# Two-layer attention kernel: another order of the score steps and maximum tiles of a group, and later slots for small work

## The diff under test

Three tables of constants change: the order of the steps in a group, the order of the maximum tiles, and slots of small work. No instruction is added, and the same tiles are computed with the same shapes. The last score step of a group is now one without a causal mask.

```diff
-STEPS = [(0, j) for j in (0, 3, 1, 2)] + [(1, j) for j in (0, 7, 1, 6, 2, 5, 3, 4)]
+STEPS = [(0, j) for j in (0, 1, 2, 3)] + [(1, j) for j in (2, 4, 1, 0, 7, 6, 5, 3)]
...
-PIECES = [(0, 0), (4, 0), (1, 0), (5, 0), (2, 0), (6, 0), (4, 1), (7, 0), (5, 1), (3, 0), (6, 1), (7, 1)]
+PIECES = [(4, 1), (7, 1), (6, 1), (3, 0), (0, 0), (7, 0), (2, 0), (4, 0), (1, 0), (5, 0), (5, 1), (6, 0)]
...
-SMALL_WORK = {(0, 10): ("o", 2), (0, 20): ("o", 3), (3, 20): ("o", 0), (3, 22): ("o", 1)}
+SMALL_WORK = {(0, 12): ("o", 2), (0, 21): ("o", 3), (3, 20): ("o", 0), (3, 22): ("o", 1)}
...
-TURN_SLOT, BACK_SLOT, HIGH_SLOT = 11, 13, 15
+TURN_SLOT, BACK_SLOT, HIGH_SLOT = 11, 15, 16
 NEXT_HALF = 8
```

## The computation

```python
for layer in (0, 1):
    xn = layernorm(x)
    q, k, v = split_heads(xn @ Wqkv)          # layer 0: ternary weights, layer 1: with bias
    scores = einsum('bhqd,bhkd->bhqk', q, k) / 4
    scores = where(causal, scores, lowest)
    attn = softmax(scores, axis=-1)
    s = merge_heads(einsum('bhqk,bhkd->bhqd', attn, v)) @ Wo
    g = silu(ffn(xn))                         # the gate
    x = x + s * g
```

## Baseline

| | before |
|---|---|
| median of 3 runs | 1732.63 us (1728.71 to 1734.99) |
| the profiled execution, its own time | 1739.11 us |
| its span in the trace | 1737.4 us |
| TensorE matmul busy | 1552.4 us (89%) |
| VectorE busy | 1283.3 us (74%) |
| ScalarE busy | 943.8 us (54%) |
| GpSimd busy | 480.1 us (28%) |
| chain that ended last | TensorE 65%, VectorE 19%, issue 7%, ScalarE 4%, DMA 3% |

### Profiler output for the unedited kernel

The page is one execution under the profiler, slowest core; times in us unless marked ns, Lnnn a source line. Parts: engine busy times, 40 slices in busy tenths (PEclk is TensorE's granted clock), DMA queues, the critical chain, the costliest instruction groups (busy, mean ns, idle before and its releaser), DMA issues.

```text
span 1737.4 us, 51731 instructions
## 1 busy us (share of the span) xinstructions
PE 1552.4 (89%) x22438; PEld 969.1 (56%) x22438; DVE 1283.3 (74%) x1923; ACT 943.8 (54%) x1354; POOL 480.1 (28%) x647
## 2 busy tenths in 40 slices
PE   4989898999999999888999999777899999999986
PEld 3867674444445444336788888565444444444443
DVE  6656635888887887747888888686687887887861
ACT  4645443666666666674444444330566566666574
POOL 1534341224324324341000000000233433333324
PEclk9999897999999999999999999887899999999998
DMA  3377620423423414104122221424531431522301
GB/s 113 128 159 173 155 97 29 99 69 94 103 59 95 113 48 132 51 23 137 39 74 74 74 74 62 83 70 85 88 95 41 132 83 44 137 74 56 97 3 50
DMA packets 119971, 148.18 MB, mean 85 GB/s; under 512 B 10720, under 2 KB 92768, under 8 KB 119392
## 3 DMA queue, kind: packets, MB, share of 16 engines
q1 hardware_dynamic: 119744, 144.88, 32.0%
HBM read 93.19 MB, written 50.86 MB: 83 GB/s over the span
## 4 chain that ended last, share of the span: by engine, by line
PE 65%; DVE 19%; issue 7%; ACT 4%; DMA 3%; SPq 1%; POOL 1%; POOLq 0%; DVEq 0%; ACTq 0%
PE ps_two L1509 12%; PE ps_ring L1487 12%; PE ps_ring L805 11%; DVE max_in L1312 11%; PE ps_ring L1440 10%; PE ps_two L842 8%; PE ps_ring L816 4%; PE ps_two L1397 3%; PE ps_ring L1445 2%; ACT a_probs L1283 2%; PE ps_ring L827 2%; DMA a_stack<-in_ones 1%; DVE a_turned L1352 1%; SPq L1079 1%; DVE f_xn L222 1%
## 5 line engine op out<-in xcount | busy, mean ns | idle before, releaser
L1312 DVE TENSOR_REDUCE max_in<-ps_ring 128x2 f32<-128x1024 f32 (+3 forms) x768 | 725.9, 952 | 228.9 <-PE ps_ring L1445 168.1
L1283 ACT ACTIVATE a_probs<-ps_ring 128x1024 f32<-128x1024 f32 (+3 forms) x768 | 605.2, 809 | 354.6 <-PE ps_ring L1487 353.4
L1440 PE MATMUL ps_ring<-a_stack 96*32 96x512 bf16 (+4 forms) x5736 | 400.8, 331 | 50.9 <-DVE max_in L1312 18.0
L1487 PE MATMUL ps_ring<-a_stack 99*32 99x512 bf16 (+3 forms) x6144 | 399.6, 332 | 48.9 <-DVE max_in L1312 34.2
L1509 PE MATMUL ps_two<-a_probs,a_v 128*17 128x512 f32 (+3 forms) x3072 | 323.7, 490 | 10.9 <-DVE a_turned L1352 4.5
L1440 PEld LDWEIGHTS ps_ring<-a_stack 96*32 96x32 bf16 (+1 forms) x5736 | 153.3, 97 | 287.9 <-issue 121.9
L1216 POOL TENSOR_SCALAR_AFFINE_SELECT a_probs<-a_probs 128x512 f32<-128x512 f32 x256 | 163.8, 640 | 529.4 <-ACT a_probs L1283 529.4
L805 PE MATMUL ps_ring<-f_xT,f_up 128*128 128x512 f32 (+1 forms) x1152 | 295.1, 408 | 11.0 <-DVE f_xT L636 4.4
L805 PEld LDWEIGHTS ps_ring<-f_xT,f_up 128*128 128x128 f32 (+1 forms) x1152 | 217.7, 192 | 67.3 <-DVE f_hid L655 6.5
L1487 PEld LDWEIGHTS ps_ring<-a_stack 99*32 99x32 bf16 x6144 | 117.2, 95 | 175.2 <-DVE max_in L1312 133.8
L842 PE MATMUL ps_two<-f_down,f_hT 128*128 128x256 f32 (+1 forms) x1152 | 161.9, 296 | 24.0 <-DVE f_hT L476 19.7
(11 more groups left out here) (102 smaller groups left out, 1325.8 us busy)
## 6 DMA issues: line engine op xcount, KB each, us to landing
a_stack<-qk_parts SPq DMA_DIRECT2D x384, 128.0 KB
qk_parts<-f_parts SPq DMA_DIRECT2D x32, 768.0 KB, 5.9
values<-f_v_out SPq DMA_DIRECT2D x16, 544.0 KB, 4.3
a_v<-values SPq DMA_DIRECT2D x64, 136.0 KB, 2.4
gate<-f_g_out SPq DMA_DIRECT2D x16, 512.0 KB, 3.0
a_g_in<-gate SPq DMA_DIRECT2D x32, 256.0 KB, 4.0
f_x_in<-in_x SPq DMA_DIRECT2D x8, 512.0 KB, 4.4
a_x_old<-in_x SPq DMA_DIRECT2D x16, 256.0 KB, 2.9
```

What stands on the lines that cost most here:

```text
L1283: nc.scalar.activation(probs[:, at:at + 2, 0:w], ps_ring[:, scores_ring(no), :, 0:w], ACT.Exp).then_inc(exp_done, 1)
L1312: nc.vector.tensor_reduce(max_in[:, gn % 2, piece, 2 * p:2 * p + 2, i], ps_ring[:, max_ring(no), :, 0:w], AX.X, ALU.max).then_inc(max_take ...
L1440: ins = nc.tensor.matmul(out[c:c + strip, e, 0:w], q_stack[g][0:PRODUCTS, head, i * P + c:i * P + c + strip], k_stack[g][0:PRODUCTS, head, ...
L1487: ins = nc.tensor.matmul(ps_ring[c:c + VW, scores_ring(no), e, 0:w], k_stack[g][0:PRODUCTS + MAXROWS, head, j * P + c:j * P + c + VW], q_s ...
```

## A guess before measuring

No engine full, TensorE and VectorE alternately holding the slot: their larger needs per pair fall from 28.8 to 27.8 us a group, 1.1 with projections, 35 us over 32 groups. Half counted, about 18 us, gave 1715 us (1690 to 1744).

## Measured

Faster: a run takes 2.7% less time than it did.

The changed kernel took 1684.71 us (median of 4 runs, 1682.78 to 1686.72) beside 1733.40 us for the kernel before (four runs, one more than in the first table): a ratio of 0.973, 95% interval 0.9709 to 0.9751, or 48.7 us less. Its profiled execution took 1685.27 us, with a span of 1683.6 us.

What follows compares the result with a forecast made beforehand.

Steps and rivals of the forecast that it cites:

- one partner for TensorE: In each pair of slots, TensorE and VectorE take turns at holding the slot; light TensorE pairs met heavy VectorE ones.
- The sum falls by 1.0 us a group, with the projections by 1.1: Larger engine need per pair of slots, summed over a group: 28.8 to 27.8 us; projections' new slots perhaps 0.1 us more.
- the prediction's prices: TensorE: 0.44 us for 512 score columns, 0.86 for weighing 512; VectorE: 1.21 per wide maximum, 0.42 per narrow one.
- Drift between pairs already hides part of it, so I count half: 18 us: Over 32 groups, drift hides part of the summed 35 us and measured groups have waits the sum lacks: about 18 us.
- the gain term: The counted gain over 32 groups: half of the summed 1.1 us a group, about 18 us in all.
- the sum's 35 us: The summed gain of 1.1 us a group over 32 groups, before half was taken.
- The turning back leaves the pair with the negated maxima: Within a group, turning back moves out of the negated maxima's pair of slots; part of the sum's fall to 27.8 us.
- The way to the other side: wide scores in all of slots 8 to 15, with a turning at slot 11, return 0.6 us a group: If one ring buffer's path binds, slot 10's added exponential returns 0.6 us a group: about 1750 us; chance of slower 0.23.

## Review

### Why the prediction missed: the direction was right, the size was not

**The main cause.** The new order of score steps and the new order of maximum tiles, taken together, spread TensorE's unchanged work more evenly over a group's slots. With both orders alone the kernel took 1693.5 us against 1732.7, 39 of the 48.7 us. In each slot TensorE makes scores and a maximum tile, and in each second one it weighs values by probabilities. The scores need a ring buffer that is free only when VectorE has reduced the maximum tile of two slots earlier. If TensorE has little to do in between, it runs out of work and waits.

Call TensorE's work from one weighing to the next, two slots later, its need. It ran from 1.53 to 2.51 us before and runs from 1.85 to 2.51 us after, with the same sum. In the kernel before, from the middle of a batch's third group to the middle of its fourth, light pairs of slots were not fast: 1.53 us of work took 2.23 us, 1.75 took 2.46 and 1.86 took 2.77, beside a turning (VectorE's transposing of a weighed half, with its reciprocal). One light pair, whose maxima were light too, did not wait: 1.85 us took 1.86. Pairs that needed 2.18 us or more took at most 0.3 us longer. In this stretch, slots 4 to 11 got 0.44 us more TensorE work (the needs sum to 8.08 instead of 7.64 us) and took 9.51 instead of 9.49 us, so that this work ran in time that was waiting before; slots 12 to 3 lost that 0.44 us and took 19.39 instead of 20.46 us.

Evenness also puts the parts in the right order. The need's standard deviation over the twelve pairs is 0.30 us before, 0.26 with the new score steps alone (1715.8 us), 0.34 with the new maximum tiles alone (1737.5 us) and 0.18 with both (1693.5 us). That is an order of four kernels and not a law: each order also changes which maximum meets which scores, and no run changed the evenness alone.

**How much of it is VectorE.** The prediction named one partner for TensorE: VectorE, whose heavy slots met TensorE's light ones. With every maximum taken over half of its columns (one of 512 columns for two heads took 0.68 instead of 1.21 us), the kernels with old and new orders and slots still differed by 27.9 us. So about 21 of the 48.7 us went with this cut of VectorE's length. Of the 6.16 us that a batch gained, 1.57 went with it; the gate stage of layer 0, where a gain of about 3 us was gone, is a part of the rest. With the exponentials shortened as well (0.72 instead of 1.02 us) the kernels differed by 30.5 us, so the 0.3 us taken off an exponential took nothing off the difference.

The 30.5 us are not free of VectorE. With both shortened, slots 14 and 15 of the old orders took 1.86 us for 1.53 us of work, and the scores in them started at 441.61 us, right behind a halved maximum that ran from 440.86 to 441.55. The two pairs of slots ahead of a weighing that waits for a turning (0.71 us on VectorE) took 0.81 us a group more than their need with the old orders and 0.30 us with the new ones, about half of what the stretch still gained (27.19 to 26.27 us). The rest fits maxima, hand-overs between engines and the 1.0 us copy of the turned maxima on ScalarE. No run removed these one by one, so their shares are open.

**"The sum falls by 1.0 us a group, with the projections by 1.1."** Measured: 1.54 us a group. The sum took the larger of TensorE's and VectorE's need in each pair of slots. Redone from the columns of the slots and the prediction's prices, its twelve larger values are 28.6 and 27.2 us, 1.4 a group, and with the turning back, the negated maxima (0.37 us) and the turning of a group's maxima (0.44 us of TensorE) 29.3 and 28.0, 1.3 a group, so 1.0 was somewhat low. But it was no model of the kernel. For the score steps alone it gave all of its gain, and the kernel was 17 us faster, 0.55 us a group by batches; for the maximum tiles alone it gave 0.5 us a group faster, and the kernel was 5 us slower. That it comes near for the whole change is luck in part. It lets an engine that is ahead in one pair of slots use that time in no other, and it lets a light slot run as fast as its work, when in fact each maximum has to be waited for within two slots.

**"Drift between pairs already hides part of it, so I count half: 18 us."** This step failed, and with it the range (1690 to 1744 us against 1684.7): the gain term was set at 0.55 us a group and measured 1.54. The 2.4 us a group by which the kernel was slower than the sum (31.2 us measured against 28.8 summed) was taken for something that would swallow the gain. It was in part what the change could shrink: TensorE's weight loads waited 4.3 us a group for maxima before and 3.3 after, and VectorE waited 3.8 us a group for masked tiles before and 2.1 after. Counted in full, the sum's 35 us would have given 1698 us, still short by 13; redone, 41 to 45 us, 1688 to 1692.

**"The turning back leaves the pair with the negated maxima."** Of little worth: the later slots alone made the kernel 4.5 us faster (ratio 0.9973, 0.9957 to 0.9989). On top of the new orders they gave about 9 us (1693.5 to 1684.7 us), 1.33 us a batch. Of these, 0.37 us came in the two groups where a turning back left that pair, 0.59 us in a batch's first group, where both projections moved, and 0.37 us in the third. What each move did was not tried alone.

**"The way to the other side: wide scores in all of slots 8 to 15, with a turning at slot 11, return 0.6 us a group."** It did not come. Slots 3 to 11, from turning to turning, took 9.50 us before and 9.52 us after in a batch's second and fourth group, and 9.85 and 9.75 us in its third.

**What the sum did not see at all.** The gate stage of layer 0 makes a group's maximum tiles early. With the new tile order it ended about 3 us sooner (265.0 to 265.1 us against 267.7 to 268.2 us with the old one, two executions of each). With halved maxima it did not (255.2 against 254.4 us).

By the Trainium skill, "Perfetto Trace Analysis", section "Identifying the Most-Contended Engine", the busy share of matmuls is no good measure of how close TensorE is to its roofline. The trace agrees: TensorE read 93% busy from 300 to 400 us in the kernel before, and the same work was still done 5% faster a batch.

### What to carry to other kernels

When two engines pass tiles through a short ring, add up each engine's need over every stretch as long as the ring, and look at the light stretches of the busiest engine as well as at the sum of the larger needs. A light stretch can't end before the partner's tile that the next work waits for, and work placed in it can cost nothing: here 0.44 us moved into slots 4 to 11 cost 0.02. Orders of two interleaved streams should be tried together. Here they were worth -17 and +5 us apart and -39 us together. A gain summed stretch by stretch should not be halved for waits that the sum can't explain, since those waits may be what the new order removes; nor is such a sum to be trusted for a part of the change before a run has shown it.

### What the runs showed of the hardware

A maximum over 1024 elements (512 columns of two heads), taken over each second column, fell from 1.213 to 0.679 us: 1.04 ns an element, and 0.145 us (twice 0.679 less 1.213) that doesn't shrink. The Trainium skill, "Perfetto Trace Analysis", section "Optimizing Scalar/DVE Operations", puts the data-access overhead of a VectorE instruction on PSUM at about 125 ns of engine-busy time, and says that profiled latency is about twice that. The 0.145 us here comes from profiled lengths and lies nearer to the first. ScalarE gained less from the same halving: an exponential over each second column, read and written, took 0.715 us, where 512 elements side by side took 0.597 us in the kernel before.
